# One loop over the pairs of heads, in place of batches of pairs with a copy of their own for each batch's last pair

### What does this kernel compute?

```python
q = apply_rope(split_heads(x @ Wq)); k = apply_rope(split_heads(x @ Wk)); v = split_heads(x @ Wv)
scores = einsum('bhqd,bhkd->bhqk', q, k) / sqrt(128)
scores = where(causal, -1e30, scores)
attn = softmax(scores)
x = x + einsum('bhqk,bhkd->bhqd', attn, v).merge_heads() @ Wo
```

### What does the change do?

`batches` had a loop over the first three batches, and in it a loop over seven pairs and a second copy of the body for the eighth pair ("last"); behind it came a loop over seven pairs of the last batch and a copy for its eighth ("final"). That is four copies of the body in each of the four streams. Now one loop runs over 31 pairs, and the "final" copy follows it: two copies. The batch number, where a body uses it, is the pair number divided by 8, worked out on the engine's registers. TensorE's two waits for the next batch's `xt` halves stood in the "last" copy alone; they now stand in every pair, with a count that for the other pairs has long been reached.

```diff
         def batches(eng, body):
-            with eng.Fori(0, B - 1) as b:
-                with eng.Fori(0, PAIRS - 1) as p:
-                    body(b * PAIRS + p, b, "middle")
-                body(b * PAIRS + PAIRS - 1, b, "last")
-            with eng.Fori(0, PAIRS - 1) as p:
-                body((B - 1) * PAIRS + p, B - 1, "middle")
+            with eng.Fori(0, NPAIR - 1) as n:
+                body(n, n // PAIRS, "middle")
             body(NPAIR - 1, B - 1, "final")
...
                         kind, idx = QKV_FILLS[s]
-                        if kind == "q" and idx in (0, 2) and kind_of_body == "last":
+                        if kind == "q" and idx in (0, 2):
 
-                            pe.wait_ge(xt_in[idx // 2], 32 * b + 64)
+                            pe.wait_ge(xt_in[idx // 2], 32 * ((n + 1) // PAIRS) + 32)
```

### What does the profiler show before the change?

How to read it: one execution, slowest core, us unless ns; L and a number is a source line. 1 busy time by engine, 2 the same in 40 slices (tenths; PEclk the granted TensorE clock), 3 DMA queues, 4 the chain that set the end, 5 groups by cost and what they waited for, 6 DMA issues and landing times. The chain is left out here.

```text
span 2239.5 us, 50457 instructions
## 1 busy us (share of the span) xinstructions
PE 2086.5 (93%) x14448; PEld 1907.3 (85%) x14448; DVE 1730.7 (77%) x4804; ACT 1359.7 (61%) x3239; POOL 1101.4 (49%) x1080
## 2 busy tenths in 40 slices
PE   6849999999999999999999999999999999999868
PEld 6848888898888888888888888888888898888668
DVE  7857778777777787788777777787887777777666
ACT  6725666666656656666656666666666666666444
POOL 4445555545544555555445444555555445544133
PEclk9969999999999999999999999999999999999879
DMA  5562111111213111111212111111221111111054
GB/s 185 198 209 74 45 40 42 39 42 47 78 37 86 47 47 42 46 41 42 74 51 69 42 47 47 47 47 42 83 81 39 39 47 43 38 41 47 10 175 156
DMA packets 107735, 148.41 MB, mean 66 GB/s; under 512 B 10752, under 2 KB 71936, under 8 KB 106752
## 3 DMA queue, kind: packets, MB, share of 16 engines
q1 hardware_dynamic: 104768, 136.88, 21.7%
q10 hardware_dynamic: 2880, 10.49, 1.4%
HBM read 76.02 MB, written 20.97 MB: 43 GB/s over the span
## 5 line engine op out<-in xcount | busy, mean ns | idle before, releaser
L1024 ACT ACTIVATE probs<-ps_s,neg_max 128x512 f32<-128x512 f32 (+3 forms) x768 | 442.3, 579 | 431.9 <-DVE neg_max L1144 431.7
L1151 DVE TENSOR_TENSOR pt_lo<-ps_t,pt_hi 128x512 fp32r<-128x512 f32 (+3 forms) x768 | 425.1, 553 | 353.8 <-ACT pt_hi L1031 345.5
L956 POOL TENSOR_TENSOR qk_lo<-qk_raw,qk_hi 128x512 fp32r<-128x512 f32 x256 | 328.3, 1293 | 504.3 <-ACT qk_hi L1008 504.3
L1031 ACT ACTIVATE pt_hi<-ps_t 128x512 fp32r<-128x512 f32 (+3 forms) x768 | 374.2, 492 | 244.5 <-PE ps_t L1308 244.0
L1308 PE MATMUL ps_t<-idn,probs 128*128 128x128 f32 x2304 | 383.2, 277 | 32.7 <-ACT probs L1024 28.1
L1308 PEld LDWEIGHTS ps_t<-idn,probs 128*128 128x128 f32 x2304 | 266.4, 140 | 86.4 <-ACT probs L1024 59.0
L1138 DVE TENSOR_REDUCE part_max<-ps_s 128x1 f32<-128x512 f32 (+3 forms) x640 | 334.3, 522 | 0.5 <-PE ps_s L1298 0.4
L1298 PE MATMUL ps_s<-qk_hi 128*128 128x512 f32 (+3 forms) x768 | 304.3, 396 | 9.0 <-issue 7.7
L1319 PE MATMUL ps_c<-pt_hi,v_hi 128*128 128x512 f32 (+3 forms) x776 | 272.4, 351 | 28.5 <-DVE pt_lo L1151 28.5
L1319 PE MATMUL ps_c<-pt_lo,v_hi 128*128 128x512 f32 (+3 forms) x776 | 270.5, 349 | 0.0
L1319 PE MATMUL ps_c<-pt_hi,v_lo 128*128 128x512 f32 (+3 forms) x776 | 270.3, 348 | 0.0
(11 more groups left out here) (120 smaller groups left out, 5688.5 us busy)
## 6 DMA issues: line engine op xcount, KB each, us to landing
qk_raw<-rot SPq DMA_DIRECT2D x256, 128.0 KB, 2.3
qk_raw<-qk_raw SPq DMA_DIRECT2D x128, 128.0 KB, 2.2
raw_q<-in_L_attn_Wq_dram SPq DMA_DIRECT2D x34, 256.0 KB, 2.6
raw_k<-in_L_attn_Wk_dram SPq DMA_DIRECT2D x34, 256.0 KB, 2.5
raw_v<-in_L_attn_Wv_dram SPq DMA_DIRECT2D x33, 256.0 KB, 2.6
raw_o<-in_L_attn_Wo_dram SPq DMA_DIRECT2D x32, 256.0 KB, 2.7
x<-x SPq DMA_DIRECT2D x16, 512.0 KB, 3.8
ffn_x_in<-in_L_attn_x_dram ACTq DMA_DIRECT2D x10, 512.0 KB, 4.3
```

Of the source, the lines that this page charges most:

```text
L956: pool.tensor_tensor(qk_lo[:, kind, h, toks], qk_raw[:, kind, h, toks], f(qk_hi[:, kind, h, toks]), ALU.subtract).then_inc(qk_lo_done, 1)
L1024: act.activation(probs[:, s % 2, CH * c:CH * c + k], ps_s[:, ci % 3, 0:k], ACT.Exp, bias=neg_max[:, s % 4:s % 4 + 1], accum_out=den[:, h, ...
L1031: act.activation(pt_hi[i // 4][:, 4 * c:4 * c + k // P, P * (i % 4):P * (i % 4) + P], ps_t[:, ci % 2, 0:k].rearrange("p (j q) -> p j q", q ...
L1151: dve.tensor_tensor(pt_lo[i // 4][:, at[0], at[1]], ps_t[:, ci % 2, 0:k].rearrange("p (j q) -> p j q", q=P), f(pt_hi[i // 4][:, at[0], at[ ...
```

### How long did it take before?

| | |
|---|---|
| time, median of 3 | 2241.18 us (2240.47 to 2242.33) |
| span of the profiled execution | 2239.5 us |
| TensorE matmul busy | 2086.5 us, 93% of the span |
| VectorE busy | 1730.7 us, 77% |
| ScalarE busy | 1359.7 us, 61% |
| GpSimd busy | 1101.4 us, 49% |
| DMA of instructions | 87 packets, 1.05 MB |

### Faster or slower?

The kernel now needs 0.64% less time.

The changed kernel takes 2228.03 us (median of 4 runs, 2225.11 to 2229.66) against 2241.76 us for the kernel before (4 runs, 2240.47 to 2242.83): a ratio of 0.9936 with a 95% interval of 0.9922 to 0.995, 13.7 us less.

What follows compares the result with a forecast made beforehand. The prediction took TensorE to bound the pairs, with little slack. It removed 3.5 + 3.4 + 3.2 + 3.4 = 13.5 us and added 0.5: 2241.2 - 13.5 + 0.5 = 2228.2 us, between 2225 and 2236.

Steps and rivals of the forecast that it cites:

- The pauses are code that isn't at hand after a far jump, not the outer loop as such: Where the outer loop jumps back over both copies, TensorE idles 3.52 and 3.2 us; read as code not at hand.
- The pauses cost 3.5 + 3.2 us: TensorE's idle time at the first scores after the two far jumps, all on the path: 3.5 and 3.2 us removed.
- The slow clock behind them costs 3.4 + 3.4 us: TensorE partly at half clock in two 10 us stretches around each pause: 3.4 us lost at each, removed by the change.
- The two waits and the divisions that the change adds to each pair cost 0.5 us: Two TensorE waits with a division and one VectorE division in each of 31 pairs, nearly all hidden: 0.5 us added.
- The rival that they stop TensorE's feed (2246.3 us): Register computations stop TensorE in every pair, 0.3 us for each of 62 waits, 18.6 us; slower by over 0.2%: 0.05.
- Nothing else in a pair gets faster: Not stated in the prediction; its sum has only the two pauses, the slow clock behind them and the added 0.5 us.

### Why was the prediction right, and where a step missed?

The main cause: before the change, each stream had two copies of the pair's code inside the outer loop, and the two jumps back over both of them made TensorE and VectorE stop for 3.2 to 3.5 us while code was fetched again, with a slow clock on TensorE behind. TensorE's branch itself took 3.65 and 3.33 us there, and 0.21 us where a loop jumps back over one copy. These two crossings took 66.46 and 66.58 us where the changed kernel takes 60.54 and 60.55: 11.95 of the 13.7 us measured.

- *The pauses are code that isn't at hand after a far jump, not the outer loop as such.* Right. With the outer loop written out and all copies kept, the kernel took 2228.18 us; with the nested loops put back around a single copy, 2230.37 us, with no pause above 1 us; with two copies in a plain loop, 2294.89 us, with 14 pauses of 3.3 us and 313 instruction packets in place of 34. The Trainium skill, page "Runtime: NRT & Kernel Launch", section "Instruction fetch mechanics", says that a taken branch whose target isn't in the current window of two pages, each of 16 KiB, forces a fetch of the target page before execution can go on. The trace agrees for the far jump: a packet on TensorE's instruction queue starts at 654.94 us, inside the branch that runs from 654.01 to 657.66 us, and there were 87 instruction packets before, 34 after. For the short jump it differs: one body is 3.5 of these packets, more than two pages, and 30 jumps back over it fetched nothing on TensorE's queue.

- *The pauses cost 3.5 + 3.2 us.* Right: the trace has 3.52 and 3.20 us ahead of the first scores, and none there after the change.

- *The slow clock behind them costs 3.4 + 3.4 us.* This is the term that was mis-sized. It took the loss of granted clock over two whole stretches of 10 us as time lost. Windows of 1 us of the kernel before, from 655 to 665 us (PE, PEld, DVE, ACT, POOL busy, granted clock, DMA share, GB/s):

```profile
655.00:656.00 1.00, 0.00 (x0) 0.00 (x0) 0.79 (x2) 1.00 (x3) 0.00 (x0) 1.00 0.03 8
656.00:657.00 1.00, 0.00 (x0) 0.00 (x0) 1.00 (x2) 1.00 (x3) 0.25 (x1) 0.75 0.00 0
657.00:658.00 1.00, 0.00 (x0) 0.00 (x0) 1.00 (x2) 0.19 (x1) 1.00 (x2) 0.50 0.00 0
658.00:659.00 1.00, 0.91 (x4) 0.92 (x5) 0.21 (x2) 0.00 (x0) 1.00 (x2) 0.50 0.09 25
659.00:660.00 1.00, 1.00 (x7) 1.00 (x7) 0.00 (x0) 0.00 (x0) 0.26 (x1) 0.50 0.03 8
...
662.00:663.00 1.00, 1.00 (x7) 1.00 (x6) 0.91 (x5) 0.44 (x2) 0.00 (x0) 0.50 0.00 0
663.00:664.00 1.00, 1.00 (x5) 0.83 (x5) 1.00 (x4) 0.81 (x4) 0.11 (x1) 0.84 0.00 0
664.00:665.00 1.00, 1.00 (x6) 0.87 (x6) 0.77 (x2) 0.00 (x0) 1.00 (x1) 1.00 0.09 16
```

  The clock fell from 1.00 to 0.50 at about 656.5 us, while TensorE was idle until 658.09 us, and a slow clock costs an idle engine nothing. From then to about 663.3 us is 5.2 us at half speed, which loses 2.6 us; around the second pause the same count, 1148.62 to about 1154.84 us, gives 3.1 us. With the pauses that makes 3.5 + 2.6 + 3.2 + 3.1 = 12.4 us against 11.95 measured, where 13.5 were forecast. The 0.4 us that remain weren't traced.

- *The two waits and the divisions that the change adds to each pair cost 0.5 us.* Not seen: a pair takes 60.57 us with them, and 60.60 us in the kernel with its outer loop written out, which has none. The rival that they stop TensorE's feed (2246.3 us) is refuted by the changed kernel itself.

- *Nothing else in a pair gets faster.* The prediction didn't say so, but its sum has no term for it, and this term was missing: pairs inside nested loops took 60.68 us and take 60.57 us now, 1.86 us over 28 pairs. The kernel with TensorE alone in a plain loop kept 60.67 us, the one with the other three streams in plain loops 60.59 us: so it comes from VectorE's, ScalarE's and GpSimd's streams. The trace has the register work at the start of each pair: on VectorE 0.160 us inside the nested loops against 0.063 us in the one loop, on ScalarE 0.128 against 0.050 us. That is the size of the 0.1 us; that it is the cause is likely and not shown, and which of the three streams counts stays open.

That the forecast 2228.2 us came so near the measured 2228.0 us is in part luck. The two crossings were charged 1.5 us too much (13.5 against 11.95), 1.1 us of it in the clock term; the sum missed 1.9 us in the other pairs and charged 0.5 us for the waits. Together the change saved 0.8 us more than the 13.0 us forecast, and the kernel before turned out 0.6 us slower in its four runs than in the three that the forecast started from.

Which stream mattered wasn't asked in the prediction, and the runs answer it: with TensorE alone changed 2237.2 us, with all but TensorE changed 2238.7 us, with both 2228.0 us. The two streams stopped side by side, and each one's pause holds the other: with VectorE's left, TensorE waited 2.36 us for exponentials. Removing TensorE's gave back 5.4 us, removing the others' 2.9 us (an interval that touches no gain), removing both 13.7.

### What carries over to other kernels?

A loop that jumps back over more code than the streams keep at hand pays a fetch at each round, here 3.2 to 3.5 us and some 2.6 to 3.1 us of slow clock behind it; look for idle time released by "issue" at the first instruction after a jump, for a loop's own branch that takes microseconds (3.65 against 0.21 us here), and for instruction packets that grow with the rounds. Either loop over one copy, or write the outer loop out so that the streams run straight on; both took 2228 us here, and two copies in each round of a plain loop made it worse by 67 us. When several streams stop at the same place, all must be mended before the gain shows.

### What did the runs show of the hardware?

- A jump back over one body of this kernel costs 0.3 us against running straight on (60.60 against 60.30 us), on all streams together; TensorE's branch itself takes 0.21 us. One body is 3.5 packets of 16 KB on TensorE's queue q8, and 30 such jumps fetched nothing there. A jump over two bodies (7 packets) cost 5.9 and 6.0 us more in the kernel before and 4.9 us on average with two copies a round, clock included, with 9.5 packets on q8 each time (2.42 MB in 148 packets, of which 15 come without the jumps).
- Straight-line code of eight copies is fetched ahead: it brought no pause above 0.52 us at the first scores of any pair but the first, on either engine.
- The granted clock fell at 18 of the 20 stops of TensorE of 2.1 to 3.6 us at far jumps, in the kernel before and in those with two copies a round, with TensorE alone changed and with all but TensorE changed. It stayed at 1.00 around one of 3.06 us and one of 2.08 us. Nor did it fall equally: with pauses of 3.2 and 3.1 us in one kernel, the two stretches around them lacked 1.7 us of clock at one place and 3.4 us at the other.
